# Self attention with keys on partitions: no transposed probabilities, sums by a product with ones

### What does this kernel compute?

```python
def _L0_attn_ref(x_q, Wq, Wk, Wv, Wo):
    q = jnp.einsum('btc,chd->bthd', x_q, Wq)
    k = jnp.einsum('btc,chd->bthd', x_q, Wk)
    v = jnp.einsum('btc,chd->bthd', x_q, Wv)
    q = _qk_norm(q)          # a * rsqrt(mean(a * a) + 1e-6), over the 128 columns of a head
    k = _qk_norm(k)
    k = jnp.repeat(k, N_REP, axis=2)
    v = jnp.repeat(v, N_REP, axis=2)
    scale = jnp.asarray(1.0 / np.sqrt(D), dtype=q.dtype)
    logits = jnp.einsum('bqhd,bkhd->bhqk', q, k) * scale
    attn = jax.nn.softmax(logits, axis=-1)
    out = jnp.einsum('bhqk,bkhd->bqhd', attn, v)
    out = out.reshape(B, Tq, -1)
    return out @ Wo
...
x = _layernorm(x + _L0_attn_ref(x, ...), axis=-1)
x = _layernorm(x + _L0_xattn_ref(x, ctx_2048, ...), axis=-1)
x = _layernorm(x + _L0_ffn_ref(x, ...), axis=-1)
```

### What was edited?

Self attention gets a function of its own. The scores of a group have keys on partitions and the 400 queries of its four heads as columns: three products in place of twelve. The queries are normalised before they are transposed, by GpSimd, as the keys were already. ScalarE takes the exponential of all 400 columns and rounds it to the hi part, VectorE subtracts for the lo part, and both go to the product with the values without a transposition. Two products with a matrix of ones put the sum of each column on all partitions of a bank of their own. VectorE takes the reciprocal of these sums and multiplies the output by it; ScalarE no longer copies the output. The order of the steps is new. The diff is cut to its core.

```diff
 SELF_ORDER = """
-    s1 e10 pT00 q2 sqq2 q3 qT2 x0' pv0 x1' qT3 o0 s2 sqq3 e20 pT10 k0' sqk0' e30 o1 s3 pT20 pv1 q0' kT1'
-    sqq0' pv2 o2 kT0' qT0' pT30 q1' pv3 o3 s0' e00' qT1' sqq1' kT2' v0' kT3'
+    q2 sqq2 s0 e0 qT1 q3 sqq3 lo0 x0' x1' s1 e1 pv0 o0 qT2 lo1 k0' sqk0' s2 e2 pv1 o1 lo2 q0' sqq0' qT3 pv2 o2 kT0'
+    kT1' kT2' s3 e3 kT3' q1' sqq1' lo3 pv3 o3 v0' qT0'
 """
+
...
+def self_attention(nc, tag, x, weights, heads_out, consts, sems):
...
+    e_sb = sbuf(nc, scope, f"{tag}_e", [P, 2, QS])
+    p_hi = sbuf(nc, scope, f"{tag}_p_hi", [P, 2, QS], F32R)
+    p_lo = sbuf(nc, scope, f"{tag}_p_lo", [P, 2, QS], F32R)
+    ones = sbuf(nc, scope, f"{tag}_ones", [P, P])
+    ones_r = sbuf(nc, scope, f"{tag}_ones_r", [P, P], F32R)
+    share = sbuf(nc, scope, f"{tag}_share", [P, QS])
+    o_sb = sbuf(nc, scope, f"{tag}_o", [P, 2, QS])
+
+    work = [psum(nc, scope, f"{tag}_work{n}", [P, 512]) for n in range(BANKS)]
+    scores = [psum(nc, scope, f"{tag}_scores{n}", [P, 512]) for n in range(2)]
+    out_ps = psum(nc, scope, f"{tag}_out", [P, 512])
+    sum_ps = psum(nc, scope, f"{tag}_sum", [P, 512])
...
+                    elif kind == "qT":
+                        pe.wait_ge(tok_normed, order.upto(SUMS, [("sq", ("q", index))], j))
+                        for h in range(PER_GROUP):
+                            last = pe.transpose(ps[:, h * SEQ:(h + 1) * SEQ],
+                                                q_tok[0:SEQ, index % 2, h * P:(h + 1) * P], consts.ident[0:SEQ, 0:SEQ])
+                        last.then_inc(work_full, 1)
...
+                    elif kind == "s":
+                        g, n = index, unit(j, index)
+                        pe.wait_ge(work_free, order.upto(WORK, [("qT", g), ("kT", g)], j))
+                        wait(pe, e_ready, n - 1)
+                        three_products(pe, scores[g % 2][0:SEQ, 0:QS], (k_hi[:, g, :], k_lo[:, g, :]),
+                                       (q_hi[:, g, :], q_lo[:, g, :]), True, True).then_inc(s_full, 1)
+                    elif kind == "pv":
+                        g, n = index, unit(j, index)
+                        if g == 0:
+                            pe.wait_ge(work_free, order.upto(WORK, [("v", 0)], j))
+                        if isinstance(j, int) and j == 0 and g == 0:
+                            pe.wait_ge(ones_ready, 1)
+                        pe.wait_ge(p_ready, n + 1)
+                        wait(pe, o_ready, n)
+                        b = g % 2
+                        pe.matmul(sum_ps[:, 0:QS], ones_r[0:SEQ, :], p_hi[0:SEQ, b, :], start=True, stop=False)
+                        pe.matmul(sum_ps[:, 0:QS], ones_r[0:SEQ, :], p_lo[0:SEQ, b, :], start=False, stop=True)
+                        three_products(pe, out_ps[:, 0:QS],
+                                       (v_hi[0:SEQ, g * P:(g + 1) * P], v_lo[0:SEQ, g * P:(g + 1) * P]),
+                                       (p_hi[0:SEQ, b, :], p_lo[0:SEQ, b, :]), True, True).then_inc(o_full, 1)
...
+                    elif kind == "sq":
+                        src, slot = norm_place(*index)
+                        act.wait_ge(work_free, order.upto(WORK, [index], j))
+                        wait(act, norm_ready, order.upto(SUMS, [("sq", index)], j - 1))
+                        wait(act, sums_ready, at(SUMS))
+                        for h in range(4):
+                            cols = slice(h * P, (h + 1) * P)
+                            last = act.activation(square[0:SEQ, cols], src[:, cols], ACT.Square,
+                                                  accum_out=sums[0:SEQ, slot, h:h + 1])
+                        last.then_inc(sums_ready, 1)
+                    elif kind == "e":
+                        g, n = index, unit(j, index)
+                        b = g % 2
+                        act.wait_ge(s_full, n + 1)
+                        wait(act, p_ready, n - 1)
+                        wait(act, o_full, n - 1)
+                        act.activation(e_sb[0:SEQ, b, :], scores[b][0:SEQ, 0:QS], ACT.Exp).then_inc(e_ready, 1)
+                        act.wait_ge(e_ready, n + 1)
+                        act.activation(p_hi[0:SEQ, b, :], e_sb[0:SEQ, b, :], ACT.Copy).then_inc(p_hi_ready, 1)
...
+                    elif kind in ("q", "k"):
+                        dve.wait_ge(work_full, at(WORK) + 1)
+                        dst, slot = norm_place(kind, index)
+                        dve.tensor_copy(dst, work[place % BANKS][0:SEQ, :]).then_inc(work_free, 1)
+                    elif kind == "lo":
+                        g, n = index, unit(j, index)
+                        b = g % 2
+                        dve.wait_ge(p_hi_ready, n + 1)
+                        wait(dve, o_full, n - 1)
+                        dve.tensor_tensor(p_lo[0:SEQ, b, :], e_sb[0:SEQ, b, :], f32(p_hi[0:SEQ, b, :]),
+                                          ALU.subtract).then_inc(p_ready, 1)
+                    elif kind == "o":
+                        g, n = index, unit(j, index)
+                        dve.wait_ge(o_full, n + 1)
+                        dve.reciprocal(share[:, :], sum_ps[:, 0:QS]).then_inc(share_ready, 1)
+                        dve.wait_ge(share_ready, n + 1)
+                        wait(dve, o_stored[g % 2], 16 * (j * (GROUPS // 2) + g // 2))
+                        dve.tensor_tensor(o_sb[:, g % 2, :], out_ps[:, 0:QS], share[:, :],
+                                          ALU.mult).then_inc(o_ready, 1)
...
+            pool.memset(ones[:, :], 1.0).then_inc(ones_set, 1)
+            for i, stages in order.runs(pool):
+                for kind, index, j, at, place in order.walk(i, stages):
+                    if kind == "sq":
+                        n = at(SUMS)
+                        src, slot = norm_place(*index)
+                        pool.wait_ge(sums_ready, n + 1)
+                        pool.tensor_tensor(means[0:SEQ, slot, :], sums[0:SEQ, slot, :], consts.qk_eps[0:SEQ, 0:4],
+                                           ALU.add).then_inc(eps_added, 1)
+                        pool.wait_ge(eps_added, n + 1)
+                        pool.tensor_tensor(norms[0:SEQ, slot, :], means[0:SEQ, slot, :], consts.neg_half[0:SEQ, 0:4],
+                                           ALU.pow).then_inc(norm_ready, 1)
+                        pool.wait_ge(norm_ready, n + 1)
+                        by_head = src.rearrange("p (g d) -> p g d", g=4)
+                        pool.tensor_tensor(by_head, by_head,
+                                           norms[0:SEQ, slot, :].unsqueeze(2).to_broadcast([SEQ, 4, P]),
+                                           ALU.mult).then_inc(tok_normed, 1)
...
-    order = Schedule(stages(CROSS_ORDER if cross else SELF_ORDER))
+    order = Schedule(stages(CROSS_ORDER))
...
-        attention(nc, ctx, "self", x, None, (wq, wk, wv), None, None, None, heads[0], consts, sems)
+        self_attention(nc, "self", x, (wq, wk, wv), heads[0], consts, sems)
```

More of the change, by code:

```diff
@@ L197, with sem, staged, chunks_for @@
 SELF_ORDER = """
-    s1 e10 pT00 q2 sqq2 q3 qT2 x0' pv0 x1' qT3 o0 s2 sqq3 e20 pT10 k0' sqk0' e30 o1 s3 pT20 pv1 q0' kT1'
-    sqq0' pv2 o2 kT0' qT0' pT30 q1' pv3 o3 s0' e00' qT1' sqq1' kT2' v0' kT3'
-"""
+    q2 sqq2 s0 e0 qT1 q3 sqq3 lo0 x0' x1' s1 e1 pv0 o0 qT2 lo1 k0' sqk0' s2 e2 pv1 o1 lo2 q0' sqq0' qT3 pv2 o2 kT0'
+    kT1' kT2' s3 e3 kT3' q1' sqq1' lo3 pv3 o3 v0' qT0'
+"""
+def self_attention(nc, tag, x, weights, heads_out, consts, sems):
+    GW = PER_GROUP * HEAD_DIM
+    KV0 = HEADS * HEAD_DIM
+    COLS = KV0 + 2 * MODEL
+    QS = PER_GROUP * SEQ
+    BANKS = 4
+    X_PARTS = 2
+    X_TILES = MODEL_TILES // X_PARTS
+    STAGE, SLOTS = 1024, 3
+    def sem(name):
+        sems.append(nc.alloc_semaphore(f"{tag}_{name}"))
+        return sems[-1]
+    order = Schedule(stages(SELF_ORDER))
+    assert count(WORK, order.body) % BANKS == 0
+    X_DONE = [("x", n) for n in range(X_PARTS)]
+    scope = ExitStack()
+    w_hi = sbuf(nc, scope, f"{tag}_w_hi", [P, MODEL_TILES, COLS], F32R)
+    w_lo = sbuf(nc, scope, f"{tag}_w_lo", [P, MODEL_TILES, COLS], F32R)
+    stage = sbuf(nc, scope, f"{tag}_w_stage", [P, SLOTS, STAGE])
+    x_raw = sbuf(nc, scope, f"{tag}_x_raw", [P, MODEL])
+    x_hi = sbuf(nc, scope, f"{tag}_x_hi", [P, MODEL_TILES, SEQ], F32R)
+    x_lo = sbuf(nc, scope, f"{tag}_x_lo", [P, MODEL_TILES, SEQ], F32R)
+    q_hi = sbuf(nc, scope, f"{tag}_q_hi", [P, GROUPS, QS], F32R)
+    q_lo = sbuf(nc, scope, f"{tag}_q_lo", [P, GROUPS, QS], F32R)
+    k_hi = sbuf(nc, scope, f"{tag}_k_hi", [P, GROUPS, SEQ], F32R)
+    k_lo = sbuf(nc, scope, f"{tag}_k_lo", [P, GROUPS, SEQ], F32R)
+    v_hi = sbuf(nc, scope, f"{tag}_v_hi", [P, MODEL], F32R)
+    v_lo = sbuf(nc, scope, f"{tag}_v_lo", [P, MODEL], F32R)
+    q_tok = sbuf(nc, scope, f"{tag}_q_tok", [P, 2, GW])
+    k_tok = sbuf(nc, scope, f"{tag}_k_tok", [P, MODEL])
+    square = sbuf(nc, scope, f"{tag}_square", [P, MODEL])
+    sums = sbuf(nc, scope, f"{tag}_sums", [P, GROUPS + 1, 4])
```

(172 more changed lines are left out.)

### Where does the old version spend its time?

The page is one execution under the profiler, slowest core; times in us unless marked ns, Lnnn a source line. Parts: engine busy times, 40 slices in busy tenths (PEclk is TensorE's granted clock), DMA queues, the critical chain, the costliest instruction groups (busy, mean ns, idle before and its releaser), DMA issues. The chain is left out here.

```text
span 3668.8 us, 67308 instructions
## 1 busy us (share of the span) xinstructions
PE 3409.0 (93%) x19203; PEld 2818.9 (77%) x19203; DVE 1940.2 (53%) x3575; ACT 1950.0 (53%) x7141; POOL 1651.1 (45%) x2063
## 2 busy tenths in 40 slices
PE   8999999999899699999999999999999889978990
PEld 6777777777688588888888888888888768857880
DVE  4333333333443466666666666666666644435446
ACT  6666666666211366656665666566656521214442
POOL 3555555455000155555555555555555525442441
PEclk9999999999899899999999999999999989989995
DMA  3111111111554311101110111011101054435337
GB/s 96 34 38 38 36 37 37 38 34 34 179 151 141 117 38 37 36 26 37 35 36 26 38 34 36 26 38 34 36 26 38 16 172 125 122 91 161 123 120 297
DMA packets 333952, 258.13 MB, mean 70 GB/s; under 512 B 150425, under 2 KB 275584, under 8 KB 333742
## 3 DMA queue, kind: packets, MB, share of 16 engines
q1 hardware_dynamic: 315886, 214.02, 20.1%
q0 software_dynamic: 10784, 29.95, 2.5%
q10 hardware_dynamic: 7200, 13.11, 1.0%
HBM read 169.87 MB, written 87.16 MB: 70 GB/s over the span
## 5 line engine op out<-in xcount | busy, mean ns | idle before, releaser
L689 POOL TENSOR_TENSOR cross_inv_sum<-cross_row_sum,neg_one 100x2 f32<-100x2 f32 x256 | 178.2, 696 | 533.1 <-ACT cross_p L555 533.1
L555 ACT ACTIVATE cross_p<-cross_p,cross_neg_max 100x361 f32<-100x361 f32 x512 | 300.9, 591 | 127.0 <-DVE cross_neg_max L651 127.0
L692 POOL TENSOR_TENSOR cross_p<-cross_p,cross_inv_sum 100x722 f32<-100x722 f32 x256 | 356.1, 1391 | 20.0
L569 ACT ACTIVATE cross_pT_hi<-cross_turn 128x400 fp32r<-128x400 f32 (+1 forms) x384 | 185.6, 502 | 253.1 <-PE cross_turn L470 252.6
L53 PE MATMUL cross_work<-cross_w_hi,cross_c_hi 128*128 128x512 f32 (+1 forms) x768 | 309.7, 403 | 11.0 <-DVE cross_v_lo L621 7.2
L53 PE MATMUL self_work<-self_w_hi,self_x_hi 128*100 128x512 f32 x768 | 312.3, 407 | 8.1 <-ACT self_w_hi L518 6.0
L55 PE MATMUL self_work<-self_w_hi,self_x_lo 128*100 128x512 f32 x768 | 304.7, 397 | 0.0
L54 PE MATMUL self_work<-self_w_lo,self_x_hi 128*100 128x512 f32 x768 | 304.4, 396 | 0.0
L55 PE MATMUL cross_work<-cross_w_hi,cross_c_lo 128*128 128x512 f32 (+1 forms) x768 | 303.9, 396 | 0.0
L54 PE MATMUL cross_work<-cross_w_lo,cross_c_hi 128*128 128x512 f32 (+1 forms) x768 | 303.2, 395 | 0.0
L647 DVE SCALAR_TENSOR_TENSOR cross_p<-cross_scores,cross_norms,cross_mask 100x361 f32<-100x361 f32 x512 | 278.0, 585 | 0.0
(11 more groups left out here) (268 smaller groups left out, 10077.3 us busy)
## 6 DMA issues: line engine op xcount, KB each, us to landing
heads<-self_o SPq DMA_DIRECT2D x128, 200.0 KB, 2.4
heads<-cross_o SPq DMA_DIRECT2D x128, 200.0 KB, 2.5
self_out_h_raw<-heads SPq DMA_DIRECT2D x24, 1024.0 KB, 6.2
cross_out_h_raw<-heads SPq DMA_DIRECT2D x24, 1024.0 KB, 6.4
cross_c_raw<-in_ctx SPq DMA_DIRECT2D x64, 256.0 KB, 3.2
experts_picked<-answers SPq DMA_DIRECT2D x25, 512.0 KB, 7.8
cross_c_raw<-in_ctx SPq DMA_DIRECT2D x32, 210.0 KB, 2.8
self_x_raw<-in_x SPq DMA_DIRECT2D x32, 200.0 KB
```

What stands on the lines that cost most here:

```text
L555: last = act.activation(p_sb[0:SEQ, g % 2, h, :], p_sb[0:SEQ, g % 2, h, :], ACT.Exp, bias=neg_max[0:SEQ, g % 2, h:h + 1], accum_out=row_su ...
L569: act.activation(pT_hi[0:kn, g % NBUF, t, :], turn[t % 2][0:kn, 0:PER_GROUP * SEQ], ACT.Copy).then_inc(pT_hi_ready, 1)
L689: pool.tensor_tensor(inv_sum[0:SEQ, g % 2, here], row_sum[0:SEQ, g % 2, here], neg_one[0:SEQ, 0:len(heads)], ALU.pow).then_inc(inv_ready, 1)
L692: pool.tensor_tensor(p_sb[0:SEQ, g % 2, here, :], p_sb[0:SEQ, g % 2, here, :], inv_sum[0:SEQ, g % 2, here].unsqueeze(2).to_broadcast([SEQ, ...
```

### How long did it take before?

| | us |
|---|---|
| median of 3 runs | 3669.41 (3668.03 to 3670.81) |
| the profiled execution | 3670.52 |
| span of its profile | 3668.8 |
| TensorE busy | 3409.0 (93%) |
| VectorE busy | 1940.2 (53%) |
| ScalarE busy | 1950.0 (53%) |
| GpSimd busy | 1651.1 (45%) |

### What was expected?

The prediction took TensorE to bound self attention at 27.9 us a batch; 1.8 us saved against 4 to 9 us of waits gave 30 to 35 us, 3740 to 3900 us in all. It forecast 3860 us, 8 in 10 between 3735 and 3945.

### What happened to the run time?

The edit cost 7.4% of the run time.

The kernel after takes 3942.07 us (3940.02 to 3943.98), the kernel before 3670.11 us in the same comparison: 272 us more, a ratio of 1.0742 with a 95% interval of 1.0723 to 1.076.

A forecast was written before the change was run, and what follows sets the result against it.

The forecast's parts named there:

- TensorE bounded the stage and is not much relieved: Self attention: TensorE busy 286.17 of 290 us; the change saves it 1.8 us a batch, 58 us in all.
- The reciprocal's price: VectorE's new reciprocal over 128x400, once a group: between 0.57 and 2.9 us, expected near the upper bound.
- the dear end: Upper bound for one VectorE reciprocal: 2.9 us, from GpSimd's power against an addition, 1007 to 199 ns.
- VectorE waits in order: Self attention: splits stand behind longer steps in VectorE's in-order queue, so TensorE waits about 4 to 9 us a batch.
- a cheap reciprocal: Reciprocal at its floor of one pass, 0.57 us: TensorE's waits come to about 4 us a batch.
- a dear one: Reciprocal at its ceiling of 2.9 us: TensorE's waits come to about 9 us a batch.
- the end of the sum: Waits set against 1.8 us saved: a batch of 30 to 35 us, 3740 to 3900 us in all.
- The forecast's own sum: Self attention, per batch: 27.9 us, less 1.8 us saved on TensorE, plus about 4 to 9 us of waits.
- its dear end: Upper end of the summed whole-kernel time, with the slow reciprocal: 35 us a batch, 3900 us.

### Why was the prediction right in direction and 82 us short?

The main cause: the new reciprocal on VectorE takes 2.65 us for each of a batch's four groups and stands in an in-order queue ahead of splits that TensorE waits for. (A batch is the work for one of the 32 sequences.) With a copy of the same 128x400 tile in its place, 0.57 us, which leaves the division out, the kernel took 3753 us in place of 3942: 189 of the 272 us lost. The other 83 us are waits of the new order that a short operation leaves too, less what TensorE saves.

The forecast was 3860 us, slower, in a range of 3735 to 3945; the time was 3942 us, just inside.

- *TensorE bounded the stage and is not much relieved.* Right in kind, wrong in size. Three wide score products for twelve narrow ones, and two products with ones for four transposes, were to save 1.8 us a batch, 58 us. A batch is 36.3 us, less 7.6 us of waits and 2.0 us of slow clock, 26.7 us of TensorE's own; before it was 27.9 us less 0.4 us of idle time, 27.5. That is 0.8 us a batch, 26 us. Three other kernels of the new form, all at a granted clock of 0.99 (the copy in place of the reciprocal, another order of the steps, both at once), leave 26.1 to 26.6 us without their waits, so it is at most 1.4. A part of the shortfall is seen in the timeline: behind each wait at full clock the next product follows after 0.26 to 0.31 us in place of 0.18 to 0.23.
- *The reciprocal's price.* No row had one. Bounds of 0.57 us (one pass) and 2.9 us (by the ratio of a power to an addition on GpSimd), with the dear end held likely: it took 2.65 us. That the ratio of another engine came so near is luck. The Trainium skill, "VectorE: DVE Perf Modes", section "Walkthrough: the 8-slice pipeline in each mode", calls it an iterative divide with a repeat count of 8. The trace agrees in that a column takes several times what it takes in a copy: copies of 400 and 512 columns take 569 and 688 ns, 1.06 ns a column, so the reciprocal's extra 2.08 us are 4.9 columns' time more for each column, 5.9 in all and not 8 (an estimate, with the fixed part of a copy).
- *VectorE waits in order.* Right: it was only 60% busy, and TensorE waited for it all the same. Each wait that was named is in the trace: the scores of the last group (s3) behind the split of its queries (1.6 us), the second projection for the next sequence (q1') behind the split of the first transposed keys, kT0' (up to 2.6), the last group's product with the values (pv3) behind the copy of q1' (1.3), s2 behind the output step o0 (0.7), pv2 behind o1 (0.7). They and three small ones come to 7.6 us a batch, where 4 us had been worked out for a cheap reciprocal and 9 for a dear one. With the cheap copy they came to 4.3.
- *The step that failed* is the end of the sum: a batch of 30 to 35 us, at the most 3900 us. It had no term for TensorE's clock. In the idle time of up to 2.6 us ahead of q1' the granted clock was 0.61 and behind it 0.50, which is 1.2 GHz; in every third batch it was at 0.50 already behind the two shorter waits before that. The slow products took 2.0 us a batch, some 64 us over 32 batches. With eight extra products put into that idle time the kernel took 3894.6 us, 47 us less, though the clock still fell in a part of the batches. The Trainium skill, "Advanced Engine Details and Errata", section "Clock Domains", says that this clock is gated to 1.2 GHz when the array is idle; the 0.50 agrees, though an idle time of 2.45 us in another order did not bring it down.
- *The balance.* 7.6 us of waits and 2.0 us of clock, less 0.8 us of TensorE's saving and 0.4 us of idle time that was there before, make 8.4 us a batch, 269 of the 272 us. The saving is what the other three leave over, so the sum closes by itself; the waits and the clock are measured.
- *The range.* The forecast's own sum with the measured 7.6 us of waits, 27.9 less 1.8 and 7.6 more, gives 33.7 us a batch, some 3855 us, nearly the forecast. What is missing up to 3942 us is the clock and the smaller saving. That the time still lies inside the range, by 3 us, is owed to the width put on top of the sum, 45 us above its dear end, and is luck.

Moving the splits ahead of the long reciprocal did not help much: 3877 us, since the next group's output then waits for the same reciprocal at a single bank (2.45 us at the longest place).

### What carries over to other kernels?

A division saved by a product with ones is not saved: the sums then stand on 128 partitions and 400 columns, and the reciprocal is paid for each column where the old form paid for four columns a group. Price a new operation on an engine with room by how long it holds that engine's queue between two steps that the bound engine waits for, not by the engine's busy share. And when a tightly packed TensorE gets waits, look at the granted clock behind them: they may be paid for twice, here with 7.6 and 2.0 us a batch.

### What was not expected of the hardware?

Behind a wait of 2.57 us the granted clock stood at 0.50, after 1.00, for 4.4 us of full work. The length of the last wait alone does not decide that. In the reordered kernel TensorE waited 2.45 us for o1 and went on at full pace: the granted clock was 1.00 in the wait and in the 3.7 us behind it. With o2 moved behind kT2', and in every third batch of the kernel after, the clock was at 0.50 behind waits of 0.72 and 1.62 us. Ahead of the 2.57 us TensorE had waited 0.71 and 1.62 us in the 4.7 us before it; ahead of the 2.45 us it had worked for 4.2 us without a wait. Whether this is what tells them apart was not tried.
